# Query and key loads issued at the head of each step of SyncE's program, in a relative-position attention kernel

## The chip, the cores and the metric

The kernel runs on one core of a Trainium2 chip. The metric is the device time of one execution in microseconds, lower is better. Engines are named as in the profile: TensorE (PE; PEld is its weight load), VectorE (DVE), ScalarE (ACT), GpSimd (POOL) and SyncE (SP), whose program here does nothing but issue DMAs and wait.

## What is computed

An attention layer with relative positions, followed by a feed-forward layer with ternary weights. Batch 8, sequence 512, width 128, 16 heads of 8 columns. Cut to what matters:

```python
q, k, val = (heads of xn @ Wq + bq, xn @ Wk + bk, xn @ Wv + bv)
p  = (pe @ Wpos).reshape(s, H, HD)
AC = einsum('bihd,bjhd->bhij', q + u, k)
BD = einsum('bihd,jhd->bhij', q + v, p)
BD = _relative_shift(BD)          # pad one zero column, reinterpret rows of 513 as rows of 512
attn = softmax((AC + BD) / sqrt(d))
out = einsum('bhij,bjhd->bihd', attn, val).reshape(b, s, d) @ Wf + bf
x = x + out
x = x + layernorm(gelu(x_norm @ ternary(W_fc))) @ ternary(W_proj)
```

The shift is what the transfers are for: the 512 x 512 scores BD of one head are written to DRAM as rows of 513 elements (one leading zero) and read back as rows of 512, from an offset.

## The kernel before

A unit is one head of one batch: 128 units. A step k of batch b handles several units at once, at fixed lags. TensorE makes the raw scores (BD before the shift) of unit k (`raw_scores`, L1106, four tiles); ScalarE copies them to `raw` with the zero column (L603); SyncE writes them to DRAM in two halves (L415). Two steps later (`LAG_READ`) SyncE reads the shifted scores of that unit into `score`, again in two halves (L423). Two further steps later (`LAG_SCORE` = 4) TensorE makes the content scores AC (L1118), and VectorE adds them to `score` and takes row maxima (L804), then subtracts the maxima (L814). At lag 5 TensorE transposes the scores (L1134) and ScalarE takes the exponential (L611); at lags 6 and 7, once in four steps each, the products with the values follow (`pv_ps`, L1152). The preparation of the next batch (prep), the rest of the attention of the batch before (post) and the feed-forward tail of the one before that (tail, with `proj` in step 7) are spread over the steps of a batch as extra work on fixed steps, through one PSUM bank, `aux_ps`.

What the steps below need of the order of work:

- TensorE's step: content tiles 0 and 1, raw tiles 0 and 1, products with values where due, raw tiles 2 and 3, the extra work of the step, then transposes 0, content 2, transposes 1, content 3, transposes 2 and 3. The first raw tile of an even step waits for its query rows (L1100). Content tile 1 waits for VectorE's last sum of the unit before (L1117). Transposes wait for all four subtractions (L1127).
- VectorE's step begins by waiting for both read halves of its unit (L794).
- ScalarE's step: four raw copies, four exponentials, in order; the copies wait for the raw write of two steps ago (L601).
- SyncE's step: for each half t a wait for ScalarE's copies (L414), the raw write (L415), and the shifted read (L423), where the first read also waits for its raw writes and for TensorE's transposes of an old unit (L420, L422). Then, on even k, `load_q(b, k + 2)`: two DMAs that bring the query rows of the next two units, with four-fold split and both halves of the array filled from one source (L368). Then `load_k(b, k)`: two DMAs with the key rows of unit k-1, wanted by TensorE in step k+3 (L384). Then the loads and stores of the extra work (L348, L439, L450, L357).
- The waits of the two loads: `load_q` waits for the batch's queries to be stored (`q_stored`) and for the content scores of unit k-5 (`content_done`), `load_k` for `k_stored` on a batch's first unit and for the content scores of that same unit k-5. Query rows have four slots of two units, key rows four slots of one.

All these DMAs are issued by SyncE in program order on one hardware queue.

Of the kernel before, what the change touches and what calls it, by code (L numbers as in the profile page):

```python
# [14 lines left out]
B, S, D, H = 8, 512, 128, 16  # L15
# [44 lines left out]
def fixed(b):  # L60

    return isinstance(b, int)


def has_units(b):
    return not fixed(b) or b < B


def has_prep(b):
    return not fixed(b) or b < B - 1  # L70
# [6 lines left out]
def has_post(b):  # L77
    return not fixed(b) or 1 <= b <= B


def has_tail(b):
    return not fixed(b) or b >= 2
# [6 lines left out]
def draining(b):  # L89

    return fixed(b) and b == B
# [7 lines left out]
def steps(b):  # L99


    late = 2 if draining(b) else 0
    return [(k, k - late) for k in range(H + late)]
# [25 lines left out]
def at(ap, b):  # L129

    if isinstance(b, int):
        return ap[b]
    rest = " ".join(f"d{i}" for i in range(len(ap.shape) - 1))
    first, *others = rest.split()
    return ap[bass.ds(b, 1)].rearrange(f"o {rest} -> (o {first}) {' '.join(others)}")
# [7 lines left out]
def build(nc, x, wq, bq, wk, bk, wv, bv, wpos, wf, bf, u, v, gamma, beta, w_fc, ln_w, ln_b, w_proj, pe_t, out):  # L143
    ctx = ExitStack()
    with ctx:
# [177 lines left out]
        def unit(b, k, lag=0):  # L323

            n = b * H + (k - lag)
            if isinstance(b, int) and not 0 <= n < UNITS:
                return None
            return n

        def turn(b, k, lag, period=RING):  # L330

            return b * (H // period) + (k - lag) // period
# [7 lines left out]
        @block.sync  # L340
        def _(sp):
            sp.dma_start(wpos_sb[:], wpos).then_inc(pos_w_loaded, 16)
            sp.dma_start(pe_sb, pe_t).then_inc(pos_w_loaded, 16)

            def load_x(b):
                if not (isinstance(b, int) and b == 0):
                    sp.wait_ge(k_stored, b * 32)
                sp.dma_start(x_prep[:], at(x, b).rearrange("(p t) d -> p t d", p=P)).then_inc(x_loaded, 16)  # L348

            def store_split(b, kinds):  # L350

                for kind in kinds:
                    sp.wait_ge(split_lo, b * 3 + kind + 1)
                    for part in range(2):
                        row = (2 * kind + part) * HD
                        rows = at(q_dram, b)[:, row:row + HD, :] if kind < 2 else at(k_dram, b)[:, :, part, :]
                        sp.dma_start(rows, split[:, kind, part, :].bitcast(F32)  # L357
                                     ).then_inc(q_stored if kind < 2 else k_stored, 16)

            def load_q(b, k):  # L360

                slot = k // 2 % RING
                sp.wait_ge(q_stored, b * 64 + 64)
                n = b * H + k
                if not (isinstance(n, int) and n < 2 * RING):
                    sp.wait_ge(content_done, (n - 2 * RING + 2) * T)
                for i in range(2):
                    sp.dma_start(q_rows[64 * i:64 * i + 64, slot, :].bitcast(F32),  # L368
                                 at(q_dram, b)[k + i].unsqueeze(1).to_broadcast([4 * HD, 2, S])).then_inc(q_loaded[slot], 16)

            def load_k(b, k):

                n = unit(b, k, 1)
                if n is None:
                    return
                b, k = n // H, n % H
                slot = k % RING
                if k == 0:
                    sp.wait_ge(k_stored, b * 32 + 32)
                if not (isinstance(n, int) and n < RING):  # L380
                    sp.wait_ge(content_done, (n - RING + 1) * T)
                for part in range(2):
                    row = 64 * (k % 2) + 2 * HD * part
                    sp.dma_start(k_rows[row:row + 2 * HD, slot, :].bitcast(F32),  # L384
                                 at(k_dram, b)[k].rearrange("d r m -> (d r) m")).then_inc(k_loaded[slot], 16)

            load_x(0)
            for dst, src in ((wq_sb, wq), (wk_sb, wk), (wv_sb, wv)):
                sp.dma_start(dst[:], src).then_inc(prep_w_loaded, 16)
            sp.dma_start(bv_all[:], bv.partition_broadcast(P)).then_inc(prep_w_loaded, 16)  # L390

            sp.wait_ge(pos_lo, 1)
            for part in range(2):
                sp.dma_start(p_dram[:, :, part, :], split[:, 0, part, :].bitcast(F32)).then_inc(pos_stored, 16)
            sp.wait_ge(pos_stored, 2 * 16)
            sp.wait_ge(zeroed_pool, 1)
            for unit_row in range(2):
                for part in range(2):
                    row = 64 * unit_row + 2 * HD * (2 + part)
                    sp.dma_start(pos_rows[row:row + 2 * HD, unit_row:H:2, :].bitcast(F32),  # L400
                                 p_dram[unit_row:H:2].rearrange("h d r m -> (d r) h m")).then_inc(pos_loaded, 16)
            store_split(0, (0, 1, 2))
            sp.wait_ge(zeroed_dve, 1)
            load_q(0, 0)

            def body(b):
                for k, o in steps(b):
                    n, m = unit(b, k), unit(b, k, LAG_READ)
                    for t in range(0, T, 2):
                        if n is not None:  # L410
                            slot = k % RING
                            if t == 0 and n >= RING:
                                sp.wait_ge(shifted_read[slot], (turn(b, k, 0) + 1) * 32 - 32)
                            sp.wait_ge(raw_copied, n * T + (t + 2))  # L414
                            sp.dma_start(raw_dram[slot].rearrange("(p t m) -> p t m", p=P, m=ROW)[:, t:t + 2, :],  # L415
                                         raw[:, k % 2, t:t + 2, :]).then_inc(raw_written[slot], 16)
                        if m is not None:
                            slot = (k - LAG_READ) % RING
                            if t == 0:
                                sp.wait_ge(raw_written[slot], turn(b, k, LAG_READ) * 32 + 32)  # L420
                                if m >= RING:
                                    sp.wait_ge(turned, (m - (RING - 1)) * T)  # L422
                            sp.dma_start(score[:, slot, t:t + 2, :],  # L423
                                         raw_dram[slot][S:S + S * S].rearrange("(p t m) -> p t m", p=P, m=S)[:, t:t + 2, :]
                                         ).then_inc(shifted_read[slot], 16)

                    if has_units(b):
                        if k % 2 == 0 and k + 2 < H:
                            load_q(b, k + 2)
                        elif k + 2 == H and has_prep(b):  # L430
                            load_q(b + 1, 0)
                    load_k(b, k)

                    if has_prep(b) and k == 0:
                        load_x(b + 1)
                    if has_post(b) and o == 8:
                        if has_tail(b) and not draining(b):
                            sp.wait_ge(aux_free, bank_index(b, "proj") + 1)
                        sp.dma_start(x_of(b - 1)[:], at(x, b - 1).rearrange("(p t) d -> p t d", p=P)).then_inc(post_x_loaded, 16)  # L439
                    if last_tail(b) and o == 9:  # L440
                        for t in range(0, T, 2):
                            sp.wait_ge(aux_free, bank_index(b, "proj") + (t + 2))
                            sp.dma_start(out[B - 1].rearrange("(p t) d -> p t d", p=P)[:, t:t + 2, :],
                                         y_out[:, t:t + 2, :]).then_inc(y_stored, 16)
                    elif has_tail(b) and o == 9:
                        if draining(b):
                            sp.wait_ge(late_y, 1)
                        else:
                            sp.wait_ge(aux_free, bank_index(b, "proj") + 1)
                        sp.dma_start(at(out, b - 2).rearrange("(p t) d -> p t d", p=P), y_out[:]).then_inc(y_stored, 16)  # L450
                    if has_prep(b) and 11 <= k <= 13:
                        store_split(b + 1, (k - 11,))

            bodies(sp, body)
            sp.wait_ge(y_stored, 16 * (B - 1) + 2 * 16)

# [762 lines left out]
```

## Time and profile before

| what | value |
|---|---|
| median of 3 runs | 989.0 us (986.62, 989.0, 989.45) |
| the profiled execution | 984.15 us, of which the span 982.4 us |
| TensorE busy | 824.5 us (84%) |
| VectorE busy | 728.8 us (74%) |
| ScalarE busy | 656.7 us (67%) |
| GpSimd busy | 131.5 us (13%) |
| mean granted TensorE clock | 0.974 |
| DMA | 316.63 MB, mean 322 GB/s; SyncE's queue busy 91.4% of 16 engines' span |

The span runs from the first to the last instruction; 1.75 us of the execution lie around it. A DMA share of 1.0 in a stretch says that on the mean all 16 DMA engines had packets under way for the whole stretch; where transfers overlap, the share can pass 1. Times in the rows are microseconds from the start of the span.

### The profile page before, as it was taken

How to read it: one execution, taken by the hardware profiler on the slowest of the kernel's cores; microseconds unless marked ns; L12 is line 12 of the kernel's file. 1: busy time of each engine (PE TensorE's matmuls, PEld its weight loads, DVE VectorE, ACT ScalarE, POOL GpSimd, SP SyncE). 2: the span in 40 equal slices, each digit the busy share in tenths (PEclk: the TensorE clock that was granted, in tenths of full speed). 3: DMA queues.
4: the chain of work that ended last, by engine and by line, in shares of the span. 5: the costliest groups of instructions: out<-in, count | busy, mean ns of one | idle time of the engine just before them, and what ended most of it. 6: DMA issues, size and time to landing. Idle time of an engine off the chain costs nothing.

```text
span 982.4 us, 15786 instructions
## 1 busy us (share of the span) xinstructions
PE 824.5 (84%) x4844; PEld 525.4 (53%) x4844; DVE 728.8 (74%) x2101; ACT 656.7 (67%) x1167; POOL 131.5 (13%) x355
## 2 busy tenths in 40 slices
PE   2479878988889988988888988888899888899867
PEld 0255555555565555655555555655556555556525
DVE  5267666977877878787868779787878778678854
ACT  3357666776866777666866678577777767656553
POOL 5101000230121101230112101220102301101000
PEclk9979999999999999999999999999999999999998
DMA  6799999999998999899998999899998999999600
GB/s 126 248 383 356 373 360 372 356 339 366 362 375 316 334 375 372 311 347 369 357 342 284 345 391 370 307 332 370 374 364 296 353 367 327 364 311 334 243 0 22
DMA packets 107459, 316.63 MB, mean 322 GB/s; under 512 B 17776, under 2 KB 19440, under 8 KB 107376
## 3 DMA queue, kind: packets, MB, share of 16 engines
q1 hardware_dynamic: 104400, 314.96, 91.4%
q10 hardware_dynamic: 2976, 0.66, 0.3%
q8 instruction: 39, 0.64, 0.3%
q14 instruction: 44, 0.36, 0.1%
HBM read 165.88 MB, written 149.68 MB: 321 GB/s over the span
## 4 chain that ended last, share of the span: by engine, by line
PE 42%; DMA 13%; DVE 12%; ACT 10%; SPq 4%; issue 4%; POOL 1%; DVEq 0%; ACTq 0%
PE act_ps L1134 12%; DMA q_rows<-q_split 12%; PE pv_ps L1152 7%; PE ac_ps L1118 7%; PE act_ps L1106 6%; ACT raw L603 4%; PE aux_ps L1037 3%; DVE score L814 3%; ACT prob_t L611 2%; PE aux_ps L1025 2%; DVE stats L721 2%; DVE score L804 2%; SPq L415 1%; ACT hid L640 1%; PE aux_ps L1051 1%
## 5 line engine op out<-in xcount | busy, mean ns | idle before, releaser
L611 ACT ACTIVATE prob_t<-act_ps 128x512 f32<-128x512 f32 x512 | 286.2, 606 | 145.5 <-PE act_ps L1134 138.7
L603 ACT ACTIVATE raw<-act_ps 128x512 f32<-128x512 f32 x512 | 270.4, 607 | 134.7 <-PE act_ps L1106 132.4
L804 DVE CUSTOM_DVE_ANT_0 score<-ac_ps,score 128x512 f32<-128x512 f32 x512 | 340.1, 682 | 11.1 <-DMA score<-raw 11.1
L814 DVE TENSOR_SCALAR score<-score,row_max 128x512 f32<-128x512 f32 x512 | 247.7, 502 | 127.8 <-PE ac_ps L1118 82.7
L1134 PE MATMUL act_ps<-ident,score 128*128 128x128 f32 x2048 | 297.9, 279 | 40.9 <-DVE score L814 35.4
L1134 PEld LDWEIGHTS act_ps<-ident,score 128*128 128x128 f32 x2048 | 241.9, 143 | 145.5 <-issue 71.3
L1118 PE MATMUL ac_ps<-k_rows,q_rows 128*128 128x512 f32 x512 | 239.8, 494 | 20.1 <-DVE row_max L804 18.3
L1106 PE MATMUL act_ps<-pos_rows,q_rows 128*128 128x512 f32 x512 | 165.4, 428 | 47.0 <-DMA q_rows<-q_split 46.6
L1106 PEld LDWEIGHTS act_ps<-pos_rows,q_rows 128*128 128x128 f32 x512 | 92.3, 195 | 125.7 <-DMA q_rows<-q_split 56.7
L1152 PE MATMUL pv_ps<-prob_t,v_cols 128*32 128x512 f32 x1024 | 139.3, 618 | 3.9 <-ACT prob_t L611 3.9
L1118 PEld LDWEIGHTS ac_ps<-k_rows,q_rows 128*128 128x128 f32 x512 | 94.7, 193 | 58.6 <-DVE row_max L804 44.8
L484 POOL TENSOR_TENSOR newton<-rstd 128x4 f32<-128x4 f32 x60 | 14.4, 240 | 340.4 <-DVE var L752 337.3
L511 POOL TENSOR_TENSOR v_cols<-v_new,bv_all 128x64 f32<-128x64 f32 x64 | 18.6, 327 | 226.6 <-PE pv_ps L1152 225.1
L1152 PEld LDWEIGHTS pv_ps<-prob_t,v_cols 128*32 128x32 f32 x1024 | 20.6, 109 | 44.0 <-issue 39.1
L829 DVE COPY hid<-aux_ps 128x512 f32<-128x512 f32 x28 | 19.4, 691 | 31.0 <-PE aux_ps L1051 31.0
L804 DVE DVE_READ_ACCUMULATOR2_ANT row_max<- 128x1 f32 x512 | 41.6, 81 | 0.0
L499 POOL TENSOR_TENSOR split<-split 128x512 fp32r<-128x512 f32 x24 | 31.9, 1333 | 46.9 <-ACT split L583 46.5
L1051 PE MATMUL aux_ps<-fc_w,x2n_t 128*128 128x512 f32 x56 | 28.6, 593 | 0.0
L840 DVE RECIPROCAL o_sum<-o_sum 128x128 f32<-128x128 f32 x32 | 28.0, 919 | 0.0
L529 POOL TENSOR_TENSOR x_post<-x_post,bf_all 128x512 f32<-128x512 f32 x7 | 9.4, 1348 | 129.1 <-DMA x_post<-L_attn_x 129.1
L721 DVE BATCH_NORM_STATS2 stats<-hid 128x6 f32<-128x512 f32 x32 | 20.5, 677 | 4.8 <-ACT hid L640 2.6
L1025 PEld LDWEIGHTS aux_ps<-proj_w,hid_t 128*128 128x128 f32 x192 | 21.9, 192 | 2.7 <-ACT hid_t L617 2.7
(117 smaller groups left out, 553.9 us busy)
## 6 DMA issues: line engine op xcount, KB each, us to landing
raw<-raw SPq DMA_DIRECT2D x256, 513.0 KB, 6.6
score<-raw SPq DMA_DIRECT2D x256, 512.0 KB, 7.3
q_rows<-q_split SPq DMA_DIRECT2D x128, 128.0 KB, 6.8
q_split<-split SPq DMA_DIRECT2D x32, 256.0 KB, 4.9
k_rows<-k_split SPq DMA_DIRECT2D x256, 32.0 KB, 6.0
k_split<-split SPq DMA_DIRECT2D x16, 256.0 KB, 5.3
x_prep<-L_attn_x SPq DMA_DIRECT2D x9, 256.0 KB, 5.7
x_post<-L_attn_x SPq DMA_DIRECT2D x7, 256.0 KB, 5.5
```

The lines of the kernel that those rows point to most:

```text
L499: nc.gpsimd.tensor_tensor(lo, lo.bitcast(F32), split[:, kind, 0, :].bitcast(F32), ALU.subtract).then_inc(split_lo, 1)
L603: nc.scalar.activation(raw[:, k % 2, it, 1:ROW], act_ps[it][:], ACT.Copy).then_inc(raw_copied, 1)
L611: nc.scalar.activation(prob_t[:, prob_slot((k - LAG_EXP) % H), jt, :], act_ps[jt][:], ACT.Exp, scale=SCALE).then_inc(exp_done, 1)
L721: nc.vector.bn_stats(stats[:, t, :], src[:, t, :]).then_inc(done, 1)
L804: nc.vector.tensor_tensor_reduce(out=s, in0=ac_ps[it % 2][:], in1=s, scale=1.0, scalar=LOWEST, op0=ALU.add, op1=ALU.max, accum_out=row_max ...
L814: nc.vector.tensor_scalar(s, s, row_max[:, c:c + 1], None, ALU.subtract).then_inc(shifted_max, 1)
L1025: last = nc.tensor.matmul(dst[:, t * D:(t + 1) * D], hid_t[:, c, t * P:(t + 1) * P], proj_w[:, c, :], start=(c == 0), stop=(c == FT - 1))
L1051: last = nc.tensor.matmul(bank_of(b, use)[:], x2n_t[:, t * P:(t + 1) * P], fc_w[:], start=True, stop=True)
L1106: nc.tensor.matmul(act_ps[it][:], q_rows[:, slot, it * P:(it + 1) * P], pos_rows[:, k, :], start=True, stop=True).then_inc(raw_done, 1)
L1118: nc.tensor.matmul(ac_ps[it % 2][:], q_rows[:, q_slot, it * P:(it + 1) * P], k_rows[:, slot, :], start=True, stop=True).then_inc(content_d ...
L1134: last = nc.tensor.transpose(act_ps[jt][:, it * P:(it + 1) * P], score[:, slot, it, jt * P:(jt + 1) * P], ident[:])
L1152: last = nc.tensor.matmul(pv_ps[32 * i:32 * i + 32, :], v_cols[:, jt, gl * GROUP + i, :], prob_t[:, prob_slot(gl * GROUP + i), jt, :], sta ...
```

## The change

SyncE's program alone is changed. In each step the query load (even steps) and the key load move from behind the raw writes and shifted reads to ahead of them. Each keeps its own waits, its sizes and its slots, and the two keep their order. The other loads and stores of a step stay where they were.

```diff
             def body(b):
                 for k, o in steps(b):
+                    if has_units(b):
+                        if k % 2 == 0 and k + 2 < H:
+                            load_q(b, k + 2)
+                        elif k + 2 == H and has_prep(b):
+                            load_q(b + 1, 0)
+                    load_k(b, k)
                     n, m = unit(b, k), unit(b, k, LAG_READ)
                     for t in range(0, T, 2):
...
-                    if has_units(b):
-                        if k % 2 == 0 and k + 2 < H:
-                            load_q(b, k + 2)
-                        elif k + 2 == H and has_prep(b):
-                            load_q(b + 1, 0)
-                    load_k(b, k)
 
                     if has_prep(b) and k == 0:
                         load_x(b + 1)
```

## Rows read from the trace of the kernel before

**Rows 1.** The page: busy time of each engine; DMA's busy tenths in 40 slices.

```profile
PE 824.5 (84%) x4844; PEld 525.4 (53%) x4844; DVE 728.8 (74%) x2101; ACT 656.7 (67%) x1167; POOL 131.5 (13%) x355
...
DMA  6799999999998999899998999899998999999600
```

**Rows 2.** The page: the chain that ended last, shares of the span by line.

```profile
PE act_ps L1134 12%; DMA q_rows<-q_split 12%; PE pv_ps L1152 7%; PE ac_ps L1118 7%; PE act_ps L1106 6%; ACT raw L603 4%; PE aux_ps L1037 3%; DVE score L814 3%; ACT prob_t L611 2%; PE aux_ps L1025 2%; DVE stats L721 2%; DVE score L804 2%; SPq L415 1%; ACT hid L640 1%; PE aux_ps L1051 1%
```

**Rows 3.** The waits: waiter, what it waited for, us in total, times, longest.

```profile
PE act_ps L1106 <- DMA q_rows<-q_split: 46.6, 27, 7.3
...
DVE score L814 <- DMA score<-raw: 41.0, 34, 3.7
```

**Rows 4.** The waits of SyncE's queue, same columns.

```profile
SPq L414 <- ACT raw L603: 215.5, 86, 6.2
```

**Rows 5.** Instructions of L368, L384 (duration ns min/median/max); issues (KB, us to landing).

```profile
L368 SPq DMA_DIRECT2D q_rows<-q_split x128: 518/851/1643, 29.8 to 895.7; - x128
...
L384 SPq DMA_DIRECT2D k_rows<-k_split x256: 318/578/1887, 39.7 to 917.7; - x128
...
raw<-raw SPq DMA_DIRECT2D x256, 513.0 KB, 6.6
...
q_rows<-q_split SPq DMA_DIRECT2D x128, 128.0 KB, 6.8
...
k_rows<-k_split SPq DMA_DIRECT2D x256, 32.0 KB, 6.0
```

**Rows 6.** Windows: stretch, engines' busy us; then granted clock, DMA share, GB/s.

```profile
40.00:160.00 120.00, 94.21 (x502) 62.18 (x502) 76.56 (x220) 76.76 (x143) 6.68 (x15) 0.89 1.03 366
...
400.00:520.00 120.00, 105.40 (x644) 67.85 (x642) 91.40 (x270) 83.00 (x148) 17.93 (x57) 0.99 0.98 339
...
496.00:500.00 4.00, 4.00 (x30) 2.33 (x33) 2.77 (x8) 3.33 (x7) 0.00 (x0) 1.00 1.02 404
...
504.00:508.00 4.00, 2.99 (x11) 0.67 (x11) 1.14 (x4) 1.09 (x2) 0.00 (x0) 0.66 0.87 315
...
524.00:528.00 4.00, 3.89 (x27) 3.09 (x25) 4.00 (x12) 3.78 (x8) 0.00 (x0) 1.00 0.53 148
```

**Rows 7.** Timeline, batch 4, steps 4 and 6: start, us, engine, instruction, [idle before].

```profile
494.98 1.79 SPq L368 DMA_DIRECT2D q_rows<-q_split  x2
...
503.04 0.88 DVE L814 TENSOR_SCALAR score<-score,row_max 128x512 f32<-128x512 f32 x2 [1.67 <-DMA score<-raw]
...
505.01 1.04 PE L1106 MATMUL act_ps<-pos_rows,q_rows 128*128 128x512 f32 x2 [2.64 <-DMA q_rows<-q_split]
...
505.98 1.94 PE L1152 MATMUL pv_ps<-prob_t,v_cols 128*32 128x512 f32 x8
...
509.21 0.60 PE L1134 MATMUL act_ps<-ident,score 128*128 128x128 f32 x4
```

**Rows 8.** Timeline, batch 4, steps 0 and 1.

```profile
464.58 0.88 DVE L814 TENSOR_SCALAR score<-score,row_max 128x512 f32<-128x512 f32 x2 [0.59 <-DMA score<-raw]
...
469.48 0.50 PE L1118 MATMUL ac_ps<-k_rows,q_rows 128*128 128x512 f32 x1 [0.41 <-DVE row_max L804]
...
470.21 0.88 DVE L814 TENSOR_SCALAR score<-score,row_max 128x512 f32<-128x512 f32 x2 [0.78 <-DMA score<-raw]
```

**Rows 9.** Timeline: the first read, then step 6 of batches 1 and 7.

```profile
52.01 0.69 DVE L804 CUSTOM_DVE_ANT_0 score<-ac_ps,score 128x512 f32<-128x512 f32 x1 [11.08 <-DMA score<-raw]
...
170.86 0.73 PE L1106 MATMUL act_ps<-pos_rows,q_rows 128*128 128x512 f32 x2 [0.32 <-DMA q_rows<-q_split]
...
843.73 0.88 DVE L814 TENSOR_SCALAR score<-score,row_max 128x512 f32<-128x512 f32 x2 [1.93 <-DMA score<-raw]
...
844.79 0.72 PE L1106 MATMUL act_ps<-pos_rows,q_rows 128*128 128x512 f32 x2 [1.97 <-DMA q_rows<-q_split]
...
845.44 1.06 PE L1152 MATMUL pv_ps<-prob_t,v_cols 128*32 128x512 f32 x8
...
847.45 0.60 PE L1134 MATMUL act_ps<-ident,score 128*128 128x128 f32 x4
```

## The prediction

> **What bounds the kernel now.** First read the busy shares and the slices [rows 1]: TensorE is busy 84% of the span, VectorE 74%, ScalarE 67%, and from the second slice to the end of the loop the DMA digits are 8 or 9. So nothing is free: TensorE sets most of the pace and the transfers are close behind it. The chain of waits [rows 2] agrees: after TensorE's transposes (L1134) the next largest entry, 12%, is the landing of the query loads, the very transfer that the change moves. The table of waits [rows 3] gives the size: TensorE sat 46.6 us, 27 times, until a query load had landed. Beside it stands the wait that could take its place: VectorE waited 41.0 us, 34 times, for the shifted read (`score<-raw`).
>
> All these transfers go through SyncE's one queue, in program order. I write a step as w1 r1 w2 r2 Q K: the two raw halves written, the two reads, the query pair (even steps only), the key pair. An even step carries two halves of raw, 513 KB each, the two reads of the same size, two Q of 128 KB and two K of 32 KB [rows 5]; Q and K come last, behind 2 MB. What that does in step 6 of one batch [rows 7]: Q is issued in step 4 at 494.98, lands 9.4 us later, and TensorE, idle 2.64 us, takes it at 505.01; r2 of the same step had been awaited by VectorE until 503.04. Reads and queries run late together, the read a little earlier.
>
> **Part by part.** Nothing is added or removed: 128 Q and 256 K issues go to the head of their steps, past L413 to L425, with their waits (`q_stored`, `k_stored`, `content_done`). Those waits now stand ahead of w1 r1 w2 r2, and ScalarE (for the raw buffer) and VectorE (for the reads) depend on what queues behind. `content_done` asks for the content scores of unit k-5, which TensorE finishes within step k-1, before it starts the raw scores of step k; w1 needs those raw scores copied. So the wait ends before w1's own does and costs nothing while it does. Once a batch Q also waits for the stored queries of the next one; the last of these stores is issued at the end of step 12, a whole step ahead of the new place, and by the Q landing as the nearest row (6.8 us [rows 5]) it is there about when step 14 begins: nothing, or a us or two seven times if it is late, which the range takes in.
>
> *Issue time.* An even step's Q and K take 2 x 0.851 + 2 x 0.578 = 2.86 us of SyncE (medians of L368 and L384 [rows 5]), an odd step's K 1.16 us. The cover is the time in which SyncE waits for ScalarE's raw copies, 215.5 us in 86 waits, 2.5 us each [rows 4]. I count the issue as hidden; without cover it costs up to 2.86 us per even step on w1 r1 w2 r2 (the second rival).
>
> *Transfers.* r2 of an even step now has 256 + 64 KB more ahead of it, r2 of an odd step 64 KB: at 380 GB/s (between 339 and 404 [rows 6]) 0.84 and 0.17 us. Bounds: 0, where Q and K went into an idle queue, and the issue time on top where they did not. The middle is taken, because in fast stretches the queue is full (share 1.02 [rows 6]).
>
> *The 46.6 us of query waits, sorted by place:*
> 1. Step 6 of batches 1 to 7, seven waits: 0.32+0.89+0.61+2.64+1.65+1.45+1.97 = 9.53 us [rows 7, 9] (the first, the largest and the last of the seven stand there). Here the wait ends a DMA-bound stretch: afterwards the DMA share falls to 0.87 and later 0.53 [rows 6] and TensorE leads. After the change the next late thing is the read. Last case: the read of 843.73 lands at 844.57, VectorE subtracts two maxima (0.88), so the transposes may start at 845.45; TensorE by itself, without its 1.97 us, would come to them at 847.45 - 1.97 = 845.48. In batch 4 [rows 7]: 503.04 + 0.84 + 0.88 = 504.76 against 509.21 - 2.64 = 506.57. TensorE is later in all seven, by 0.03 us at the closest, so all 9.5 us count.
> 2. The clock: in batch 4 the eight `pv_ps` products after the stall take 1.94 us and not the 1.06 us of batch 7 [rows 7, 9], with the granted clock 0.66 in that stretch [rows 6]. +0.9 us.
> 3. Step 0, six waits, 1.53+1.89+1.35+1.13+0.77+1.53 = 8.2 us: counted at nothing. Batch 4 shows why [rows 8]. The read ended VectorE's wait at 464.58, VectorE's step then takes 4.9 us, and TensorE's second content product waits for its last sum, until 469.48. With the read at 465.42 this comes at 470.3; the next read ended its wait at 470.21 and will at 470.4. Query or no query, VectorE and the reads set step 1.
> 4. Batch 0 and the head of batch 1, five waits, 10.9 us: nothing, as the transfers are saturated there (share 1.03, 366 GB/s over 40 to 160 us [rows 6]); those 10.9 us are the upper bound.
> 5. The first three waits, 14.8 us: one query pair, 256 KB, moves into an empty queue before 36 us, 256 KB / 366 GB/s = 0.7 us. The rest is filled by the first read, for which VectorE waits until 52.01 [rows 9].
> 6. Six scattered waits, 3.3 us: nothing taken, 3.3 at most.
> The cost of 0.17 us on the odd reads that end the step 0 stretch, seven times: -1.2 us.
>
> Sum: 9.5 + 0.9 + 0.7 - 1.2 = 9.9 us. The profiled execution took 984.15 us (span 982.4 and 1.75 around it), which would become 974.2. It lies 4.85 us below the median of the three runs, 989.0, so the forecast for a median is 989.0 - 9.9, rounded 979.0 us.
>
> **Rivals.** *The transfers set the time and order is nothing.* For it: the DMA digits [rows 1], and a share of 0.98 even over 400 to 520 us [rows 6]. Then every wait saved at a query comes back at a read, and the time stays at 989, plus or minus 3. Against it: the same window averages 339 GB/s while one stretch of 4 us reaches 404 and another falls to 148 [rows 6]; the queue has room after each step 6. The Trainium skill (DMA: Bandwidth & Descriptors, Specifications) states about 358 GB/s as the HBM limit of one core; by that rule the loop, at 339, would stand an estimated 5% from its floor and the fast stretches at it, and this rival would hold. The trace speaks against it as a hard limit here, with 404 GB/s [rows 6].
>
> *Slower: the reads lose their issue slots.* If SyncE has no cover, r1 and r2 of even steps come later by the 0.84 us and by what is uncovered, x, of 2.86. In step 0 VectorE then ends at 470.3 + x against a next read at 470.4, so x is lost six times; in step 6 the transposes wait for VectorE and the 9.5 us shrink. With x = 1 the two nearly cancel (5.6 lost, 5.9 left); from about 1.1 us the kernel is slower; with x = 2 step 0 loses 11.6, step 6 gains nothing, and the time is about 989 + 11 = 1000 us. For it: in saturated stretches the issues stretch (Q up to 1.64 us each [rows 5]). Against it: that cover [rows 4], and that a saturated queue delays whatever SyncE issues, in either order.
>
> *More: the query wait was the whole limit.* If reads gain as much from the shorter stalls as they lose, all waits after the start go, 46.6 - 14.8 = 31.9 us: 957 us. For it: 12% of the chain. Against it: VectorE waits for a read until just ahead of nearly each of these queries, 2.0 us ahead in batch 4 and 1.1 us in batch 7 [rows 7, 9].
>
> *It does nothing because `content_done` holds the loads back to where they were.* w1 depends on later work than that wait, so this is excluded but for a few hundredths, which I put with no change.
>
> **How the numbers follow.** Forecast, 970 to 985: 0.48, time 979.0. Full gain, 950 to 970: 0.13. Transfers set the time, 986 to 992: 0.23. Slower, 992 to 1010: 0.16. Within 0.3% (3 us, about what a measurement of this kernel can tell from no change) lies the third case: faster 0.61, same 0.23, slower 0.16. A range of 965 to 992 leaves out most of the full gain, 0.09, and 0.11 of the slower case. The forecast's own range is 970 to 985.
>
> **What the profile after would show.** Step 1: TensorE's wait for queries falls from 46.6 us to little more than that of the first loads, and landing of Q from 6.8 us to under 5. Step 2: VectorE's wait for reads rises from 41.0 to 50 or 60 us, in even steps. Step 3: the transposes of step 6 start within about 2 us of the read's landing, as against 3.7 us (843.73 to 847.45) and 6.2 us (503.04 to 509.21) before [rows 7, 9]. Step 4: SyncE's wait for ScalarE falls below 215.5 us, by what Q and K now fill of it. The forecast is wrong if the reads' wait grows by as much as the queries' falls, or if w1 is issued over 1 us behind the copy it waits for in most even steps.

## The result, and the profile after

The changed kernel takes 961.68 us (median of 4 runs, 960.7 to 965.07), the kernel before 987.81 us on the same chip; the ratio is 0.9738, 95% interval 0.97 to 0.9776, or 25.9 us less. The forecast was 979.0 us with a range of 965 to 992, so the sign was right, the size was too small by more than half, and the time lies below the range. The two profiled executions took 984.15 and 961.53 us, 22.6 us apart; the one before was a quick one of its kind, so what is read from the two traces adds up to 22.6 and not to 25.9.

The page of the changed kernel, lines that answer to [rows 1] and [rows 2], and the group of L1106 (instructions | busy us, mean ns | idle before and what ended it):

```profile
PE 820.1 (85%) x4844; PEld 526.2 (55%) x4844; DVE 723.4 (75%) x2101; ACT 657.4 (68%) x1167; POOL 131.3 (14%) x355
...
DMA  6799999999999999999999999999999999999600
...
PE act_ps L1134 16%; DMA score<-raw 10%; PE ac_ps L1118 9%; PE pv_ps L1152 8%; PE act_ps L1106 5%; ACT raw L603 3%; DVE score L814 3%; PE aux_ps L1037 3%; PE aux_ps L1025 2%; DVE score L804 2%; DVE stats L721 2%; ACT prob_t L611 2%; PE aux_ps L1051 2%; SPq L421 2%; ACT hid L640 1%
...
L1106 PE MATMUL act_ps<-pos_rows,q_rows 128*128 128x512 f32 x512 | 160.6, 418 | 6.8 <-DMA q_rows<-q_split 4.6
```

The query load has left the chain, and the shifted read stands where it stood, with 10%. TensorE's wait for queries fell from 46.6 to 4.6 us. The waits of the changed kernel (waiter, cause, us in total, times, longest), which answer to [rows 3] and [rows 4]; L420 of the changed kernel is L414 of the one before:

```profile
DVE score L814 <- DMA score<-raw: 71.1, 41, 3.2
PE act_ps L1134 <- DVE score L814: 49.0, 43, 2.7
DVE score L814 <- PE ac_ps L1118: 32.9, 57, 2.6
PE ac_ps L1118 <- DVE row_max L804: 23.9, 45, 5.3
...
SPq L420 <- ACT raw L603: 163.9, 76, 4.4
```

The same waits in the kernel before, beyond those of [rows 3]:

```profile
DVE score L814 <- PE ac_ps L1118: 82.7, 81, 4.9
...
PE act_ps L1134 <- DVE score L814: 35.4, 32, 2.3
...
PE ac_ps L1118 <- DVE row_max L804: 18.3, 43, 0.9
```

Three changes carry the story. VectorE waits 30.1 us more for reads (71.1 against 41.0). It waits 49.8 us less for TensorE's content products: that wait was 82.7 us before and is 32.9. And TensorE, which waited 35.4 and 18.3 us for VectorE (at L1134 and L1118), now waits 49.0 and 23.9. TensorE's idle time, span less busy, went from 157.9 to 139.6 us: 42.0 us of query wait gone, 19.2 back at VectorE, 4.5 in small items. Its busy time fell by 4.4 us. Together 22.7 us, the difference of the spans.

### The profile page after: what moved, and what is told of

Read it like the earlier page. It is cut to its first block, busy times and chain, and to the rows that moved or that the text cites. A ratio compares the mean times of both kernels' runs of the same rounds, so it can differ in the third digit from the quotient of the medians.

```text
span 959.7 us, 15786 instructions
## 1 busy us (share of the span) xinstructions
PE 820.1 (85%) x4844; PEld 526.2 (55%) x4844; DVE 723.4 (75%) x2101; ACT 657.4 (68%) x1167; POOL 131.3 (14%) x355
## 4 chain that ended last, share of the span: by engine, by line
PE 49%; DVE 12%; DMA 10%; ACT 9%; SPq 5%; issue 4%; POOL 1%; DVEq 0%; ACTq 0%
PE act_ps L1134 16%; DMA score<-raw 10%; PE ac_ps L1118 9%; PE pv_ps L1152 8%; PE act_ps L1106 5%; ACT raw L603 3%; DVE score L814 3%; PE aux_ps L1037 3%; PE aux_ps L1025 2%; DVE score L804 2%; DVE stats L721 2%; ACT prob_t L611 2%; PE aux_ps L1051 2%; SPq L421 2%; ACT hid L640 1%
## 5 line engine op out<-in xcount | busy, mean ns | idle before, releaser
L1134 PE MATMUL act_ps<-ident,score 128*128 128x128 f32 x2048 | 298.4, 279 | 55.2 <-DVE score L814 49.0
L1134 PEld LDWEIGHTS act_ps<-ident,score 128*128 128x128 f32 x2048 | 241.1, 143 | 162.7 <-DVE score L814 79.0
L814 DVE TENSOR_SCALAR score<-score,row_max 128x512 f32<-128x512 f32 x512 | 242.2, 492 | 107.7 <-DMA score<-raw 71.1
L1118 PE MATMUL ac_ps<-k_rows,q_rows 128*128 128x512 f32 x512 | 241.0, 496 | 25.5 <-DVE row_max L804 23.9
L1106 PE MATMUL act_ps<-pos_rows,q_rows 128*128 128x512 f32 x512 | 160.6, 418 | 6.8 <-DMA q_rows<-q_split 4.6
L1106 PEld LDWEIGHTS act_ps<-pos_rows,q_rows 128*128 128x128 f32 x512 | 93.8, 193 | 75.1 <-issue 49.3
L1118 PEld LDWEIGHTS ac_ps<-k_rows,q_rows 128*128 128x128 f32 x512 | 95.0, 193 | 67.2 <-DVE row_max L804 53.7
L1037 PE MATMUL aux_ps<-heads_out,pick_heads 128*128 128x512 f32 x32 | 15.8, 615 | 9.4 <-ACT split L583 8.6
```

The source lines that it names most:

```text
L814: nc.vector.tensor_scalar(s, s, row_max[:, c:c + 1], None, ALU.subtract).then_inc(shifted_max, 1)
L1037: last = nc.tensor.matmul(aux_ps[:], pick[:, half, :], heads_out[:, half, :], start=(half == 0), stop=(half == 1))
L1106: nc.tensor.matmul(act_ps[it][:], q_rows[:, slot, it * P:(it + 1) * P], pos_rows[:, k, :], start=True, stop=True).then_inc(raw_done, 1)
L1118: nc.tensor.matmul(ac_ps[it % 2][:], q_rows[:, q_slot, it * P:(it + 1) * P], k_rows[:, slot, :], start=True, stop=True).then_inc(content_d ...
L1134: last = nc.tensor.transpose(act_ps[jt][:, it * P:(it + 1) * P], score[:, slot, it, jt * P:(jt + 1) * P], ident[:])
```

## Experiments

The ratios are to the kernel before, with their 95% intervals. The experiments are edits of SyncE's step; Q, K, w1, r1, w2, r2 are as in the prediction, and the order before was w1 r1 w2 r2 Q K.

### Which of the two loads: Q alone, K alone

```diff
+                    if has_units(b):
+                        if k % 2 == 0 and k + 2 < H:
+                            load_q(b, k + 2)
...
                     for t in range(0, T, 2):
...
                     load_k(b, k)
```

> Only the query load goes to the head of the step; the key load stays behind the reads. Theory A (the gain is the query load's alone, as it was the only load of the two that anyone waited for): ratio to the kernel before 0.974, within 0.004 of the whole change; TensorE's wait for queries falls from 46.6 us to about 5. Rival B (the key load's place carries part of it, since it stood ahead of the next step's first raw write and took 1.16 us of issue there): about 0.985.

Measured: 957.38 us, ratio 0.9743 (0.9686 to 0.9799). The second kernel is its complement, `load_k` at the head and the query load behind the reads.

> Only the key load goes to the head; the query load stays behind the reads. Theory A: 0.998 to 1.002, TensorE's wait for queries stays between 40 and 50 us. Rival B: 0.985 to 0.99, with the query wait down by 10 us or more, because the queries are no longer followed by keys and the next raw write is issued sooner.

Measured: 985.1 us, ratio 1.0009 (0.9972 to 1.0046). The waits of the two kernels, queries alone at the head first:

```profile
DVE score L814 <- DMA score<-raw: 59.2, 37, 3.0
...
PE act_ps L1106 <- DMA q_rows<-q_split: 3.6, 1, 3.6
```

```profile
PE act_ps L1106 <- DMA q_rows<-q_split: 43.5, 28, 7.8
...
DVE score L814 <- DMA score<-raw: 38.9, 34, 2.8
```

Theory A holds and B falls: the whole gain is the query load's. The keys at the head bring nothing. With them there as well, VectorE's wait for reads is 71.1 and not 59.2 us, which does not show in the time.

### How much earlier: Q between the halves

```diff
                     for t in range(0, T, 2):
+                        if t == 2:
+                            if has_units(b):
+                                if k % 2 == 0 and k + 2 < H:
+                                    load_q(b, k + 2)
...
                         if n is not None:
```

> The query load is issued between the two halves of its step (after the first read, ahead of the second raw write); keys last. Theory A in the form that the query wait shrinks with each microsecond of earlier issue: some 2 us earlier than before and some 3 us later than at the head, so a query wait of 15 to 25 us and a ratio of 0.983 to 0.988. Rival C (any place ahead of the second read suffices, because what delayed the queries was the last megabyte before them): a query wait under 8 us and 0.974 to 0.977.

Measured: 965.26 us, ratio 0.9813 (0.9746 to 0.988). Its waits (lines one further on):

```profile
DVE score L815 <- DMA score<-raw: 68.7, 42, 3.8
...
PE act_ps L1107 <- DMA q_rows<-q_split: 8.6, 4, 3.7
```

Neither form was right. Against the start of TensorE's first raw product of the same step, the query pair is issued 1.4 us earlier than before, in the median, and 2.6 us later than with queries alone at the head. That little removes nearly all of the query wait (8.6 us are left), close to what rival C had, but the time gains only seven tenths of the whole change's gain. One candidate for the rest is the read wait, 68.7 against 59.2 us with Q at the head, since here Q stands right ahead of r2's half. That is a reading of two waits, not a test, and the intervals of the two ratios overlap.

### Place by place: Q at the head in some steps only

Three kernels each move the query load in a part of the steps and leave the rest as before; they test the prediction's terms one by one. The condition under which the load is issued at the head is, in the three:

```diff
-                    if has_units(b):
+                    if has_units(b) and (k == 4):
...
+                    if has_units(b) and (k == 14):
...
+                    if has_units(b) and (b == 0 or (b == 1 and k <= 2)):
```

> The query load goes to the head in step 4 alone (it serves step 6, the one place that the prediction counted in full); all other loads stay. The prediction's term 1: 9.5 us less, plus 0.9 of clock, so about 10 us, 0.990; read from the two traces unit by unit, the same steps gave 9.1 us in the whole change. If the waits merely moved on to a later query load, less than 5 us would show, 0.995 or more.

Measured: 976.18 us, ratio 0.9896 (0.9815 to 0.9978), 10.3 us at the 988.21 us of the kernel before in this comparison. The timeline of its step 6 in batch 4 (lines five further on), to be held against [rows 7]:

```profile
501.80 0.63 PE L1111 MATMUL act_ps<-pos_rows,q_rows 128*128 128x512 f32 x2
...
503.18 0.88 DVE L819 TENSOR_SCALAR score<-score,row_max 128x512 f32<-128x512 f32 x2 [2.24 <-DMA score<-raw]
...
504.36 0.60 PE L1139 MATMUL act_ps<-ident,score 128*128 128x128 f32 x4
```

TensorE goes into the raw products without a wait, VectorE waits for the read, and the transposes start 1.2 us after it, not 6.2. The 10.3 us agree with terms 1 and 2, 10.4 us, though the interval of this run alone reaches from 2 to 18 us.

> The query load goes to the head in step 14 alone (it serves step 0 of the next batch). The prediction's term 3: nothing, at worst 1.2 us slower, 1.000 to 1.001, because VectorE and the next read set step 1 whatever the query does. The new theory (VectorE's step after the late read was itself prolonged by TensorE's stall, 0.65 us in batch 4): 6 us in batches 2 to 7 and 2 to 3 us in front of batch 1, whose step 0 waited 4.0 us; 0.990 to 0.994, with the waits of step 0 gone.

Measured: 979.87 us, ratio 0.9925 (0.9878 to 0.9972), 7.4 us. The term that had been put at nothing is worth nearly as much as the one that was counted. The timeline of step 0 in batch 4 of this kernel, to be held against [rows 8]:

```profile
463.12 1.07 PE L1111 MATMUL act_ps<-pos_rows,q_rows 128*128 128x512 f32 x4
464.91 0.88 DVE L819 TENSOR_SCALAR score<-score,row_max 128x512 f32<-128x512 f32 x2 [1.36 <-DMA score<-raw]
...
467.00 0.49 DVE L819 TENSOR_SCALAR score<-score,row_max 128x512 f32<-128x512 f32 x1
...
469.16 0.50 PE L1123 MATMUL ac_ps<-k_rows,q_rows 128*128 128x512 f32 x1 [0.42 <-DVE row_max L809]
```

From the read to TensorE's second content product it is 4.25 us here and was 4.90 before. The row that the prediction passed over stands between the two rows of [rows 8], on VectorE's timeline of the kernel before:

```profile
467.33 0.49 DVE L814 TENSOR_SCALAR score<-score,row_max 128x512 f32<-128x512 f32 x1 [0.65 <-PE ac_ps L1118]
```

VectorE's "4.9 us step" held 0.65 us of waiting for TensorE's third content product, and TensorE was late with it because it had stood at the query. The stall had been counted as VectorE's own time. In this run's trace the query waits of step 0 are gone, while those of the seven steps 6 add up to 12.2 us and not 9.5: part of the wait that was removed in one place came back at later loads.

> The query load goes to the head in the whole of batch 0 and in steps 0 and 2 of batch 1, where the transfers looked saturated. The prediction's terms 4 and 5: 0.7 us, with the waits back at the reads. The new theory: the 5.2 us by which TensorE was ahead at step 5 of batch 1 in the whole change, 0.994 to 0.996, and a rate in the window of 40 to 160 us above the 366 GB/s of before (375 in the whole change), as a full queue share isn't a fixed rate.

Measured: 980.88 us, ratio 0.9946 (0.9908 to 0.9983), 5.3 us, as the new theory had it. Its window where the transfers had been called saturated, to be held against the first line of [rows 6]:

```profile
40.00:160.00 120.00, 96.93 (x533) 63.35 (x534) 80.41 (x232) 82.48 (x152) 6.44 (x15) 0.90 1.02 381
```

At a DMA share of 1.02, a little under the 1.03 of before, the rate is 381 GB/s and not 366. A full share did not mean a fixed rate.

The three parts give 10.3 + 7.4 + 5.3 = 23.0 us of the 25.9. The last two overlap in one load, that of step 0 of batch 1, and each part has an interval of 4 to 8 us to either side, so the sum is a rough one.

### Bytes: the query loads thinned, before and after the change

Both kernels leave out 448 of the 512 columns of each query load from the ninth unit on, so TensorE multiplies old query columns there.

```diff
+                cut = S if n < 2 * RING else 64
...
-                    sp.dma_start(q_rows[64 * i:64 * i + 64, slot, :].bitcast(F32),
+                    sp.dma_start(q_rows[64 * i:64 * i + 64, slot, 0:cut].bitcast(F32),
```

> The kernel before, with the query loads from the ninth unit on cut to 64 of their 512 columns, in the same place and with the same waits; the products then use old query columns, so the scores aren't the right ones, and 120 units times 128 KB times 7/8, 13.8 MB of 316.6, are not moved. Theory D, on which the prediction counted most query waits at nothing (in the fast stretches the transfers run at a fixed rate, so bytes set the time): 13.8 MB at 355 GB/s are 39 us, ratio 0.96, of which at least half where the queue is full, 0.98. Rival E (the time hangs on when a transfer is issued and lands, not on the sum of bytes): the queries still stand behind 2 MB, their wait stays over 30 us, ratio 0.99 to 1.0.

Measured in the kernel before: 965.53 us, ratio 0.9827 (0.9766 to 0.9888). TensorE's wait for queries is still 32.8 us, 19 times. That much of rival E holds, but the time fell by 17 us, between the two theories, with the interval reaching the 0.98 of theory D. TensorE's query wait itself fell by 13.8 us (46.6 to 32.8), so this run does not part the price of bytes from that of late queries.

> The changed kernel with the query loads from the ninth unit on cut to 64 of 512 columns (13.8 MB less; the products use old query columns). If bytes at a fixed rate set the time of the changed kernel, 39 us less than it, ratio to the kernel before about 0.935. If they count as in the kernel before with the same cut (0.983), the two gains would add to 0.957. If what counts is only the order, 0.970 to 0.974, with the reads' wait still at 60 us or more.

Measured in the changed kernel: 954.1 us, ratio 0.9674 (0.9618 to 0.9731). Against the change's 0.9738 that is 0.0064, some 6 us, for bytes that would take 39 us at 355 GB/s. The reads' wait, 53.1 us, is not much shorter either. If bytes cost something, it is in neither kernel as much as the fixed rate of theory D. The intervals of 0.9738 and 0.9674 overlap, so the 6 us are the weaker of the two figures.

### Beyond the change: moving the reads

With the reads as the next late thing, three orders were tried, all with Q first and K last. First Q r1 r2 w1 w2 K:

> A candidate beyond the change: at the head of the step the query load, then both shifted reads (they need nothing of this step's raw copies), then the raw writes, keys last. If reads are now what is late (71.1 us of VectorE's wait after the change, 41.0 before), they land half a step sooner, the wait falls below 35 us and the ratio to the kernel before is 0.955 to 0.968. Rival: the reads' own waits (the raw write of two steps ago, and TensorE's transposes) end so late that they hold up the raw writes queued behind them on SyncE; then ScalarE waits for raw buffers and the ratio is 0.98 to 1.01.

Measured: 974.25 us, ratio 0.9884 (0.9801 to 0.9966). Its waits:

```profile
ACT raw L603 <- DMA raw<-raw: 77.2, 44, 6.8
...
DVE score L814 <- DMA score<-raw: 5.8, 6, 1.8
```

The reads' wait all but vanished, and ScalarE now waits 77.2 us for the raw buffer, against 11.5 with queries alone at the head. The rival holds: this order is faster than the kernel before and slower than the change. Then Q w1 r1 r2 w2 K:

> A candidate: query load first, then the first raw write, both reads, the second raw write, keys last. The second read goes out about 1 us sooner, and no read stands ahead of the first raw write, so the raw buffer is not held up as with the reads first. If late reads are what is left: VectorE's wait for reads falls from 59 us (queries alone at the head) below 50 and the ratio is 0.966 to 0.972. If the second raw write's delay is paid by ScalarE: 0.976 to 0.985.

Measured: 987.38 us, ratio 0.9997 (0.996 to 1.0034), the whole gain lost. And Q w1 w2 r1 r2 K:

> The opposite dose: query load first, both raw writes, then both reads, keys last. The first read goes out about 1 us later, the second at its old place. If only the second read's landing is waited for, no change against queries alone at the head: 0.972 to 0.977. If the first read counts too, or if the reads now queue behind half a megabyte more, VectorE's wait for reads rises above 70 us and the ratio is 0.978 to 0.985.

Measured: 979.93 us, ratio 0.9952 (0.9917 to 0.9986). The waits of the two, reads together first (lines five further on in both):

```profile
ACT raw L608 <- DMA raw<-raw: 76.6, 38, 8.3
...
DVE score L819 <- DMA score<-raw: 21.9, 21, 2.9
```

```profile
DVE score L819 <- DMA score<-raw: 89.2, 47, 4.3
...
PE act_ps L1139 <- DVE score L819: 59.1, 45, 3.6
```

Both missed their expectations on the slow side. Swapping one read with one raw write, 512 KB for 513 KB, gives ScalarE 76.6 us of waiting one way and VectorE 89.2 us the other. Read so, the alternation w1 r1 w2 r2 is a balance between these two waits, and none of these orders beat the change. Why the reads together cost 0.9997 and the reads first 0.9884, with ScalarE waiting about as long in both, is not shown; VectorE's waits for reads, 21.9 against 5.8 us, go the same way. Whether a third raw buffer would let the reads go first was not tried.

## Why the prediction was right in sign and wrong in size

**The bound and the wait that takes its place** were named rightly: queries out of the chain, reads in. The likeliest rival in hindsight was "the query wait was the whole limit" at 957 us, given 0.13; 961.68 lies near it, though its full price was not reached, since 19.2 us came back at VectorE. "The transfers set the time" fell with the result, 961.68 us against 989 plus or minus 3. "Slower: the reads lose their issue slots" fell with it too, and the trace shows why: the first raw write of an even step was issued on average 0.6 us after the copy that it waits for, 0.15 before, so x was about 0.5 and not above 1.1. What spoke for that rival, that issues stretch in saturated stretches, is not in the trace before: with the DMA share taken over 2 us to either side, a query load took 0.87 us of issue on average where the share was 1.0 or more and 1.10 where it was below 0.9, and the 1.64 us issue stood at 0.97. The rival of `content_done`, given a few hundredths, did not hold either: that wait (L366) held the query loads at the head 16 times in the changed kernel, 2.2 us at most, but not back to where they were:

```profile
SPq L366 <- PE ac_ps L1118: 18.0, 16, 2.2
```

**Terms 1 and 2** (step 6 and the clock, 10.4 us): right, as far as the runs can tell. Take for each unit the start of its first raw product in the trace before, less that in the trace after: this lead of the changed kernel grows by 9.1 us from step 5 to step 7, summed over batches 1 to 7, and the move of this load alone measured 10.3 us. The timeline of the changed kernel at the place of [rows 7]:

```profile
477.83 1.91 SPq L368 DMA_DIRECT2D q_rows<-q_split  x2
...
490.93 0.63 PE L1106 MATMUL act_ps<-pos_rows,q_rows 128*128 128x512 f32 x2
...
491.49 1.06 PE L1152 MATMUL pv_ps<-prob_t,v_cols 128*32 128x512 f32 x8
491.77 0.88 DVE L814 TENSOR_SCALAR score<-score,row_max 128x512 f32<-128x512 f32 x2 [1.69 <-DMA score<-raw]
...
493.50 0.60 PE L1134 MATMUL act_ps<-ident,score 128*128 128x128 f32 x4
```

From read to transposes it is 1.7 us, as forecast under 2, and the products take 1.06 us again.

**Term 3** (step 0, "counted at nothing") is where the prediction failed most: 7.4 us by its own experiment, which includes the wait ahead of batch 1, and 5.8 us of the lead, from step 15 to step 1, in batches 2 to 7. The changed kernel's timeline in batch 4, against [rows 8]:

```profile
453.58 0.88 DVE L814 TENSOR_SCALAR score<-score,row_max 128x512 f32<-128x512 f32 x2 [0.64 <-DMA score<-raw]
...
455.66 0.49 DVE L814 TENSOR_SCALAR score<-score,row_max 128x512 f32<-128x512 f32 x1
...
457.82 0.50 PE L1118 MATMUL ac_ps<-k_rows,q_rows 128*128 128x512 f32 x1 [0.42 <-DVE row_max L804]
...
459.53 0.88 DVE L814 TENSOR_SCALAR score<-score,row_max 128x512 f32<-128x512 f32 x2 [1.77 <-DMA score<-raw]
```

The 0.65 us at 467.33 is gone, and TensorE's second content product comes 4.24 us after the read. The next read still makes VectorE wait, 1.77 us, but TensorE had other work in that step: it goes on to its raw products 0.3 us after 457.82. The step that failed is "query or no query, VectorE and the reads set step 1": it took a wait of VectorE, not of TensorE, for the limit. The added lateness of this step 0 read was also smaller than the 0.84 us charged: the read came 11.0 us sooner, while TensorE entered step 15 ahead of it 11.1 us sooner.

**Terms 4 and 5** (the start and batch 0, 0.7 us): 5.3 us by experiment, 5.2 of the lead at step 5 of batch 1. The step that failed is "as the transfers are saturated there". The windows of the changed kernel, against [rows 6], show the rate up at the same or a lower share:

```profile
40.00:160.00 120.00, 96.55 (x524) 63.47 (x528) 78.01 (x226) 81.88 (x150) 6.88 (x15) 0.90 1.02 375
...
400.00:520.00 120.00, 108.74 (x666) 69.74 (x664) 97.22 (x287) 89.73 (x160) 17.80 (x49) 1.00 0.98 355
```

The Trainium skill (DMA: Bandwidth & Descriptors, Specifications) puts the HBM limit of one core at about 358 GB/s, a stack's 716 GB/s divided by two cores. This kernel runs on one core, and 375 GB/s over 120 us here, and 381 in the kernel with batch 0 and the head of batch 1 alone changed, stand above that half; for this case the measurement decides. Within term 5 the reading was right: VectorE's first read came at 52.52, no sooner than the 52.01 of before. The gain came later, in batch 0 and the head of batch 1.

**Term 6 and the charge on the odd reads** (nothing, and 1.2 us): the rest of the lead, 22.6 - 9.1 - 5.8 - 5.2 = 2.5 us, was gained outside those places, where the prediction allowed up to 3.3; the charge did not show.

**What the profile was to show.** The query wait fell as said. The landing did not: it was to fall below 5 us, and the instructions on `q_rows` in the changed kernel say

```profile
DMA to landing us min/median/max: 2.6/6.7/10.3
```

The idea that Q would jump ahead of 2 MB was wrong. At the head of a step it queues behind the writes and reads of the step before: in step 0 of batch 4 it is issued at 450.72, 0.8 us after the last read of step 15, and a read takes a median 7.6 us to land. That the landing stays at 6.7 us agrees with the Trainium skill (DMA: Bandwidth & Descriptors, Queues, rings and completion order), by which each DMA engine takes descriptors in ring order. What it gained is time: 13.1 us from issue to use in the rows of step 6 above, 10.0 in [rows 7] (the prediction's 9.4 us is the landing of the pair's second DMA, counted from its own issue). The reads' wait rose to 71.1 us, beyond the 50 or 60 named, and not in even steps alone: 22 of its 41 waits are in even steps and 19 in odd ones. SyncE's wait for ScalarE fell to 163.9 us, as said.

## What to carry to other kernels

When a late transfer stalls an engine, look at the waits of the others for that engine before crediting them with a limit of their own: a step of VectorE's that "takes 4.9 us" here held 0.65 us of that very stall. What helped the load here was lead time and not a place ahead of other bytes, so count microseconds from issue to use against the landing. For a query pair these were 8.7 us to use and 8.1 to landing before, in the median, and 14.4 and 8.0 after. When the load is out of the way, the order of the remaining transfers may be balanced between other waits, as the three orders above suggest, so try a further move by itself before trusting it.

## What was not expected of the hardware

All 16 DMA engines were busy in both kernels over 40 to 160 us, share 1.02 to 1.03, and still the rate went from 366 to 375 and 381 GB/s as the stalls went: the share says that packets were under way, not how much more could have moved. Taking 13.8 MB out of 316.6 made the changed kernel only some 6 us shorter. And an exchange of one 512 KB read with one 513 KB write in the queue's order was worth about as much as the whole change, 0.9997 against 0.9743.
